# Attention and expert tiles in one stream: Q and K made two blocks ahead, x normalized in batches inside the stream

## The edit

Three things move. Q and K of block b + 2 (with their transposes) are made in the softmax half of block b, and their strips are loaded at the start of the max half of b + 1; before, Q and K of b + 1 were made in the max half of b and loaded at its end. Only the first 16 rows of tokens' tiles (blocks 0 to 3) are normalized ahead of block 0; batches 1, 2 and 3 (four blocks each) are normalized, transposed and given their gate logits inside the max halves of blocks 0, 1 and 3. The first expert tile of a block is transposed and multiplied up at the end of the softmax half before it. The eight early max units keep their number but sit in other slots, the sorted arrays are two instead of three and are cleared at other places, and the outputs of tiles have four buffers instead of two.

```diff
-SHARE = (0, 7, 6, 7, 6, 7, 6, 7, 6, 7, 6, 7, 6, 7, 0, 0)
+SHARE = (0, 6, 6, 6, 5, 7, 7, 7, 7, 7, 7, 7, 7, 6, 0, 0)
 FIRST = tuple(sum(SHARE[:b]) for b in range(NB + 1))
-assert FIRST[NB] == NTILE
+assert FIRST[NB] == NTILE and TILE0[1] in FIRST
...
-PAIR_AT = (0, 1, 4, 5)
-TURN_AT, Q_AT, K_AT, RECIP_AT = 0, 2, 3, 2
-EARLY = (0, 2, 4, 6, 1, 3, 5, 7)
-EARLY_AT = (1, 3, 5, 7, 8, 10, 12, 14)
-WO_AT, V_AT = 4, 9
-COMBINE = {("M", 5): (0,), ("M", 6): (1,), ("M", 7): (2,), ("M", 8): (3,),
-           ("M", 11): (4,), ("S", 11): (5,), ("M", 12): (6,), ("S", 12): (7,), ("M", 13): (8,), ("S", 13): (9,),
+PAIR_AT = (0, 1, 2, 3, 4)
+RECIP_AT, MT1_AT = 3, 5
+EARLY = (0, 1, 2, 3, 4, 5, 6, 7)
+EARLY_AT = (1, 2, 5, 6, 7, 10, 11, 12)
+V_AT, TURN_AT, WO_AT, Q_AT, K_AT = 2, 4, 6, 9, 12
+XG_AT, UP_AT = 14, 15
+LN_IN = {0: 1, 1: 2, 3: 3}
+ROUTE_IN = {2: 1, 4: 2}
+GATES_IN = {0: 0, 2: 1, 4: 2}
+SLOTS = (0, 1, 0)
+COMBINE = {("M", 6): (0,), ("M", 7): (1,), ("M", 8): (2,), ("M", 9): (3,),
+           ("M", 11): (4, 5), ("M", 12): (6, 7), ("M", 13): (8, 9),
            ("M", 14): (10, 11), ("S", 14): (12,), ("M", 15): (13,), ("S", 15): (14, 15)}
 MIX_AT = (((2, 6, 9),), ((0, 1, 2), (6, 8, 10)))
-SEND = {("S", 1): 6, ("M", 2): 12, ("S", 2): 7, ("M", 3): 12, ("S", 3): 7, ("M", 4): 4}
-ROUTE_IN = (None, 1, 2)
-FIRST_GATHER = {("S", 4): 0, ("S", 10): 4}
+SEND = {("S", 2): 8, ("M", 3): 8, ("S", 3): 8, ("M", 4): 8, ("S", 5): 6, ("S", 6): 5, ("S", 7): 5}
+FIRST_GATHER = {("M", 5): 0, ("S", 10): 4}
...
                     store_o(b - 1, 1)
-                    store_m(b, 0)
+                    if b + 1 < NB:
+                        load_qk(b + 1)
                     load_num(b - 1)
-                    load_m(b, 0)
-                for i in range(STEPS):
-                    if 0 < i < len(qs):
+                for i in range(1, STEPS):
+                    if i == mt0_at(b):
+                        store_m(b, 0)
+                    if i == MT1_AT + 1:
+                        store_m(b, 1)
+                    if i <= len(qs) - 1:
                         after_tile(qs[i - 1])
+                    if i == mt0_at(b) + 1:
+                        load_m(b, 0)
+                    if i == RECIP_AT and b > 0:
+                        store_r(b - 1)
                     if i == RECIP_AT + 1 and b > 0:
-                        store_r(b - 1)
-                    if i == Q_AT and b + 1 < NB:
-                        store_q(b + 1)
-                    if i == K_AT and b + 1 < NB:
-                        store_k(b + 1)
-                    if i == K_AT + 1:
-                        if b > 0:
-                            load_r(b - 1)
-                        if b + 1 < NB:
-                            load_qk(b + 1)
-                if b == 0:
-                    store_m(b, 0)
-                    load_m(b, 0)
+                        load_r(b - 1)
+                load_m(b, 1)
             def soft_half(b):
                 qs = tiles_of(b)
-                store_m(b, 1)
                 if len(qs):
                     after_tile(qs[-1])
-                load_m(b, 1)
                 for c in COMBINE.get(("S", b - 1), ()):
                     store_out(c)
                 load_residual(b)
                 store_o(b, 0)
+                if b + 2 < NB:
+                    store_q(b + 2)
+                    store_k(b + 2)
+                if FIRST[b + 1] == TILE0[1]:
+                    for q in range(TILE0[1], TILE0[1] + XB):
+                        load_xg(q)
                 for c in COMBINE.get(("M", b), ()):
...
-            load_x(0)
-            for dst, src in ((cols[:, 0:1], bq), (cols[:, 1:2], bk), (cols[:, 2:3], blp), (bv_col[:, :], bv),
-                             (raw[:, 0, :], wq), (raw[:, 1, :], wk), (raw[:, 2, :], wv), (raw[:, 3, :], wl),
-                             (raw[:, 4, :], wlp)):
-                sp.dma_start(dst, src).then_inc(w_in, 16)
-            for k in range(1, 4):
-                load_x(k)
-            clear(0)
-            sp.wait_ge(strips_stored, 128)
+            load_first_x(0)
+            for dst, src in ((raw[:, 0, :], wq), (raw[:, 1, :], wk), (raw[:, 4, :], wlp), (cols[:, 0:1], bq)):
+                sp.dma_start(dst, src).then_inc(w_first, 16)
+            for b in range(1, 4):
+                load_first_x(b)
+            load_x(1)
             store_q(0)
             store_k(0)
+            sp.wait_ge(strips_stored, 32)
             load_qk(0)
+            clear(0)
+            store_q(1)
+            store_k(1)
+            load_qk(1)
+            max_half(0)
+            load_x(2)
+            sp.wait_ge(dve_const, 5)
             sp.dma_start(wrec[:, :, B2:REC], b2_rows[:, :].unsqueeze(1).broadcast_to((E, P, D))).then_inc(wrec_stored, 16)
-            clear(1)
             sp.wait_ge(wrec_stored, WREC_DMAS)
-            max_half(0)
             for q in range(WB):
                 load_w(q)
+            soft_half(0)
             for q in range(XB):
                 load_xg(q)
-            clear(2)
-            soft_half(0)
-            for b in range(1, NB):
+            max_half(1)
+            clear(1)
+            load_x(3)
+            soft_half(1)
+            for b in range(2, NB):
                 max_half(b)
                 soft_half(b)
...
+            def send_some(n, batch):
+                for i in range(n):
+                    send(next(sends))
+                    if batch is not None and i < 4:
+                        rstd_of(4 * batch + i)
...
-                for i, q in enumerate(qs):
-                    if i == 0:
-                        take_xg(q)
-                    gelu(q)
-                    if i + 1 < len(qs):
-                        take_xg(q + 1)
+                for i in range(STEPS):
+                    if b == 0 and 0 < i < 5:
+                        store_record(2 * i - 2)
+                        store_record(2 * i - 1)
+                    if b in LN_IN and 3 <= i < 7:
+                        take_xTf(4 * LN_IN[b] + i - 3)
+                    if b in LN_IN and 1 <= i < 5:
+                        ln1_apply(4 * LN_IN[b] + i - 1)
+                    if i < len(qs):
+                        gelu(qs[i])
+                        if 0 < i < len(qs) - 1:
+                            take_xg(qs[i + 1], a_ps)
+                if b == 0:
+                    act.dma_start(wrec[:, :, B1:B2].rearrange("e p c -> p e c"),
+                                  b1t.rearrange("p (e c) -> p e c", e=E)).then_inc(wrec_stored, 16)
             def soft_half(b):
+                ahead_of = tiles_of(b + 1) if b + 1 < NB else ()
+                if b == 0:
+                    act.wait_ge(cleared[0], 16)
                 for n in range(UNITS):
                     softmax_exp(b, n)
-                if b == ROUTE_IN[-1]:
-                    act.wait_ge(gates_step, 1)
-                    nc.scalar.activation(dm[:, :], dm[:, :], ACT.Exp, scale=1.0 / TEMP).then_inc(gexp_ready, 1)
-            for k in range(4):
-                ln1_apply(k)
-                if k == 0:
-                    store_records()
-                for b in range(4 * k, 4 * k + 4):
-                    take_xTf(b)
+                    if n in (XG_AT, UP_AT) and len(ahead_of):
+                        take_xg(ahead_of[n - XG_AT], b_ps)
...
+                batch = LN_IN.get(b)
                 for i in range(STEPS):
-                    if i == 0 and k:
-                        a_free = turn_xg(qs[0], a_free)
-                    if i == (0 if b > 0 else 5):
-                        b_free = make_mT(b, 0, b_ps, b_free)
+                    if i == mt0_at(b):
+                        b_free = make_mT(b, 0, b_free)
+                    if i == MT1_AT:
+                        b_free = make_mT(b, 1, b_free)
                     for n in units.get(i, ()):
                         for m in (n, n + 1):
                             if b > 0 and m < len(EARLY) + 2:
                                 pe.wait_ge(exp_done, (b - 1) * UNITS + UNITS - 1 + m % 2)
                             elif b == 0 and m < 2:
-                                pe.wait_ge(xTf_ready, NB)
+                                pe.wait_ge(xTf_ready, 4)
                             else:
                                 pe.wait_ge(max_done, b * UNITS + m - 1)
                             max_scores(b, m, s_ps[:, m % 2])
-                    if b + 1 < NB:
-                        if i == Q_AT:
-                            b_free = make_q(b + 1, b_free)
-                        if i == K_AT:
-                            b_free = make_k(b + 1, b_free)
-                    if i < k:
-                        up(qs[i], None if i else (max_done, b * UNITS + len(EARLY)))
-                    if i + 1 < k:
-                        a_free = turn_xg(qs[i + 1], a_free)
-                    if i == TURN_AT and b + 1 < NB:
-                        b_free = make_xT(b + 1, b_free)
+                    if 0 < i < k:
+                        up(qs[i], None)
```

(149 more changed lines are left out.)

292 lines of the change are left out of this document (169 added, 123 removed).

## The computation

```python
xn = layernorm(x)                                  # x: 32 x 256 x 128
q = heads(xn @ Wq + bq)                            # 16 heads of 8
k = heads((xn @ Wk + bk) @ Wl + bl)
v = heads((xn @ Wv + bv) @ Wl + bl)
attn = softmax(q @ k.T * scale) @ v
a = merge(attn) @ Wo + bo
logits = (xn @ gate_w + gate_b) / 0.9              # 8 experts, the best two are kept
p = softmax(where(top2, logits, -inf))
moe = sum_e p[e] * (gelu(xn @ w1[e] + b1[e]) @ w2[e] + b2[e])
out = x + a + (layernorm(moe) * ln_g + ln_b)
```

## The kernel as it stood

| what | value |
|---|---|
| timed runs | median 1125.57 us (1117.72 to 1130.4, 3 runs) |
| profiled execution | 1128.79 us, span 1127.0 us |
| granted TensorE clock, mean | 0.808 of full |
| busy: TensorE / VectorE / ScalarE / GpSimd | 860.2 / 639.6 / 465.6 / 357.7 us |
| matmuls, weight loads | 7129 each |
| DMA | 204.19 MB, 181 GB/s mean |

### Profiler output for the unedited kernel

How to read it: one execution, slowest core, us unless ns; L and a number is a source line. 1 busy time by engine, 2 the same in 40 slices (tenths; PEclk the granted TensorE clock), 3 DMA queues, 4 the chain that set the end, 5 groups by cost and what they waited for, 6 DMA issues and landing times.

```text
span 1127.0 us, 19281 instructions
## 1 busy us (share of the span) xinstructions
PE 860.2 (76%) x7129; PEld 627.9 (56%) x7129; DVE 639.6 (57%) x1226; ACT 465.6 (41%) x757; POOL 357.7 (32%) x356
## 2 busy tenths in 40 slices
PE   2448658887889889886888689897888868975862
PEld 2447336665675748574666658474755736733431
DVE  5355526675636456463737474553636646576772
ACT  1032233544545444543545454554443523622231
POOL 1047100263747170403101010006035044354753
PEclk9555559998998989796989999896986967965556
DMA  8861653848394755637282736556382652724322
GB/s 266 248 210 43 223 171 119 291 131 302 124 321 161 237 195 187 237 134 249 95 300 94 272 109 217 194 185 217 126 281 76 202 200 84 245 79 173 103 60 86
DMA packets 122933, 204.19 MB, mean 181 GB/s; under 512 B 20504, under 2 KB 71832, under 8 KB 118680
## 3 DMA queue, kind: packets, MB, share of 16 engines
q1 hardware_dynamic: 108104, 183.19, 47.3%
q0 software_dynamic: 8192, 16.79, 4.9%
q10 hardware_dynamic: 6544, 2.98, 1.2%
HBM read 124.00 MB, written 81.02 MB: 182 GB/s over the span
## 4 chain that ended last, share of the span: by engine, by line
PE 45%; DMA 16%; DVE 13%; SPq 12%; issue 7%; ACT 5%; POOL 2%; POOLq 0%; ACTq 0%; DVEq 0%
PE ab_ps L1123 11%; DMA Ks<-k_dram 10%; PE c_ps L1146 8%; PE ab_ps L1156 6%; PE s_ps L1110 5%; DVE mx L818 5%; PE c_ps L1092 3%; DMA xs_dram<-zeros 2%; PE ab_ps L984 2%; ACT prob L599 2%; SPq L300 2%; PE ab_ps L1072 2%; SPq L263 2%; DVE ysb L832 2%; SPq L266 2%
## 5 line engine op out<-in xcount | busy, mean ns | idle before, releaser
L599 ACT ACTIVATE prob<-s_ps 128x1024 f32<-128x1024 f32 x256 | 248.6, 1023 | 306.8 <-PE s_ps L1110 300.2
L818 DVE TENSOR_REDUCE mx<-c_ps 128x4 f32<-128x1024 f32 x120 | 146.8, 1223 | 123.4 <-PE c_ps L1092 122.1
L592 ACT ACTIVATE h<-c_ps,rec_buf 128x256 f32<-128x256 f32 x340 | 137.2, 471 | 190.5 <-PE c_ps L1146 190.4
L1123 PE MATMUL ab_ps<-prob,V 128*16 128x256 f32 x2048 | 182.4, 488 | 1.7 <-DVE mT L826 1.0
L1146 PE MATMUL c_ps<-xgT,w_buf 128*128 128x256 f32 x680 | 170.2, 394 | 15.4 <-ACT xgT L583 15.4
L489 POOL TENSOR_TENSOR num<-num,rden 128x512 f32<-128x512 f32 x16 | 20.2, 1263 | 476.2 <-DMA rden<-r_dram 476.2
L1156 PE MATMUL ab_ps<-rec_buf,h 128*128 128x128 f32 x1360 | 167.6, 276 | 1.8 <-DVE q_hl L795 1.8
L1156 PEld LDWEIGHTS ab_ps<-rec_buf,h 128*128 128x128 f32 x1360 | 159.7, 192 | 4.7 <-ACT h L592 2.2
L818 DVE TENSOR_REDUCE mx<-s_ps 128x4 f32<-128x1024 f32 x136 | 159.3, 1215 | 1.4 <-PE s_ps L1092 1.0
L465 POOL DMA_INDIRECT xs_dram<-xn,dest x128 | 123.2, 963 | 84.4 <-DVE dest L770 47.0
L1146 PEld LDWEIGHTS c_ps<-xgT,w_buf 128*128 128x128 f32 x680 | 126.8, 193 | 40.0 <-ACT xgT L583 18.1
(11 more groups left out here) (145 smaller groups left out, 855.2 us busy)
## 6 DMA issues: line engine op xcount, KB each, us to landing
rec_buf<-wrec SPq DMA_DIRECT2D x85, 322.0 KB
w_buf<-in_w SPq DMA_DIRECT2D x85, 256.0 KB
Qs<-q_dram SPq DMA_DIRECT2D x16, 1024.0 KB, 6.9
Ks<-k_dram SPq DMA_DIRECT2D x16, 1024.0 KB, 9.2
o_dram<-o_sb SPq DMA_DIRECT2D x32, 512.0 KB
q_dram<-q_hl SPq DMA_DIRECT2D x48, 256.0 KB
k_dram<-k_hl SPq DMA_DIRECT2D x48, 256.0 KB, 3.2
xg<-xs_dram SPq DMA_DIRECT2D x85, 128.0 KB, 3.4
```

What stands on the lines that cost most here:

```text
L592: nc.scalar.activation(h[:, q % 2, c, :], c_ps[:, c // 2, c % 2 * TS:(c % 2 + 1) * TS], ACT.Gelu, bias=rec_buf[:, q % WB, B1 + c:B1 + c + ...
L599: nc.scalar.activation(prob[:, n % PSLOTS], s_ps[:, n % 2], ACT.Exp, scale=SCALE).then_inc(exp_done, 1)
L818: nc.vector.tensor_reduce(mx[:, 2 * s:2 * s + 2, 4 * g + j:4 * g + j + 2].rearrange("p u j -> p j u"), banks.rearrange("p j (u k) -> p j u ...
L1123: last = nc.tensor.matmul(a_ps[rows, s * SEQ:(s + 1) * SEQ], V1[:, b % 2, 2 * s + u, 4 * j + g, :], prob[:, (2 * m + j // 2) % PSLOTS, j % ...
```

## On the chip

New time over old: 1.0172, so slower.

The changed kernel took 1145.15 us (median of 4 runs, 1139.57 to 1149.12), against 1126.56 us before (4 runs). The ratio is 1.0172, 95% interval 1.0125 to 1.0218: slower by 1.7%, where 992 us was forecast. The profiled execution took 1139.57 us.

What follows compares the result with a forecast made beforehand. TensorE was taken to set the steady-state time, losing time once a block; 1125.6 - 90 (Ks wait) - 50 (start) + 10 (normalization) gave about 995 us, put at 992 for possible further low-clock savings, range 950 to 1050 us.

Steps and rivals of the forecast that it cites:

- The step on the Ks wait: In each softmax half, TensorE's wait for Ks (76.6 us) plus 50 us of lost clock, 127 us, of which 90 credited.
- 4 us a block: Behind the Ks wait, low clock was counted at about 4 us a block, 50 us over 13 blocks.
- 37 us for all that would wait in the changed stream: Softmax half: 90 of 127 us credited, for crowded products, splits and transposes sharing one PSUM bank, and other waits coming up.
- The start: Ahead of block 0: its softmax half would begin near 105 us instead of 155.7 us, a gain of 50.
- 10 given back by the normalization inside the max halves: Max halves of blocks 0, 1 and 3: moved normalization costs about 5 us each beyond the start's share, 10 us given back.
- The rival that was named: Sync engine serves expert tiles' loads late, stalling 13 max halves some 12 us each, about 1145 us; slower by over 1%: 0.04.

## Afterwards

### Why the prediction was wrong

**The main cause.** The eight max units that are made early stand in slots 1, 2, 5, 6, 7, 10, 11 and 12 of the softmax half after the change, and stood in 1, 3, 5, 7, 8, 10, 12 and 14 before. That line alone is worth more than four times the 18.6 us by which the kernel became slower. With the old slots put back, the changed kernel took 1062.9 us in place of 1145.15. With the new slots put into the kernel before, once its strips were loaded ahead, it went from 1032.8 to 1121.2 us. The two runs come from opposite ends, and say 82 and 88 us (84 for the second by the ratios to the kernel before, 0.9946 and 0.9200).

**How it acts.** All early units share one score buffer, and VectorE's reduction of one takes 1.22 us. When TensorE comes to the next unit before that reduction is done, it stops; it works in program order, so the products with V and the next scores, which need no such buffer, stop behind it. Neighbouring slots alone do not do it. Of the five neighbouring pairs of the new slots two stop TensorE in a steady half, where little of its own work lies between or VectorE comes late from other work: 0.78 us in slot 6, behind the split of the transposed x, and 2.08 us in slot 11, behind the split of Q. VectorE is also late with its copy of `o_sb` behind the bunch 5, 6, 7, so that the product with V stops for 1.42 us. In such a half TensorE is idle for 5.3 us; with the old slots the stops at the score buffer are 0.86 and 0.66 us, the one for `o_sb` is gone, and the idle time is 2.4 us.

Then the clock is taken away: after the stop of 1.42 us, 16 matmuls that had taken 1.06 us took 1.91. Idle time and clock have like parts: that half is 24.7 us long with the old slots and 30.4 with the new ones, a difference of 2.9 us of idle time and 2.8 us of longer busy time for the same matmuls. Why some stops cost clock and others not was not found: with Q and K moved back to the max half a stop of 1.42 us in the same place was followed by 16 matmuls in 1.06 us; no stop of 0.78 us had come before that one. Which of the two bunches (5, 6, 7 or 10, 11, 12) costs more was not tried.

**The step on the Ks wait: right in kind, its size right by luck.** The prediction held that TensorE lost time in each block by a wait for the strips of Q and K, and clock behind it, and gave 127 us as the worth of both, of which it credited 90. With the strips loaded ahead in the kernel before and little else moved (each block then works on the Q and K of the one before it), the time fell from 1124.5 to 1032.8 us, by 92 us. So 92 us was the worth of the wait with its clock, and not 127: in blocks 6 to 10 a softmax half lost 5.6 us of idle time, where the wait had been 7.2, and 3.1 us of busy time, where 4 us a block had been counted for the clock; blocks 1 to 4 together won only 16 us. That 90 lies so near to 92 is chance, since the 37 us were taken off for something else. The softmax halves became 20.1 us long on average, with 0.7 us of low clock. The Trainium skill, in "TensorE: Matmul & The Clock Gate", section "HAM oscillation — how this bites in real kernels", describes this pattern, a wait for DMA in each tile that makes the tile begin on the lower clock; the granted clock of 0.52 for 13 us after the wait that ended at 460 us, and of 1.00 in most of the softmax halves once the wait was gone, agree with it.

**What failed: 37 us for all that would wait in the changed stream.** The prediction took 37 us off for the products and splits of Q and K that crowd the softmax half and for other waits that come up, and had no term for the new order of the slots. The runs put 82 to 88 us on the early slots and 55 us on the pairs at the start of the max half (below). The crowding is real, but no run prices it alone: with Q and K put back into the max half, still two blocks ahead, the kernel took 1133.4 us in place of 1145.15, only 12 us less; softmax halves shrank by 6.4 us and max halves grew by 6.3, of which the moved matmuls are 2.3 us each. It also adds to the cost of the bunches: without the splits beside them the waits at the score buffer were 18.6 us in place of 40.9. But it is not needed for them. In the kernel before with the strips ahead, where Q and K are split in the max half, the new slots still made 44.5 us of such waits and cost their 84 to 88 us. The order in which two engines come to a buffer was never priced.

**A second missed term: 55 us at the start of the max half.** The change takes the first expert tile out of step 0 and leaves a pair of the block's own max units there. With the pair of step 1 behind it, nothing lies between them, so TensorE waits 1.51 and 0.63 us for VectorE, and the next product takes 3.39 us in place of 1.99. With the pairs at steps 1 to 4 the changed kernel took 1090.4 us. It is the same mechanism on another buffer: a use too soon after the one before. This is smaller than the early slots, but mending it alone would also have made the changed kernel the faster one.

**The start was sized nearly well, its price was not.** Forecast was a gain of 50 us ahead of block 0, by softmax half 0 beginning at 105 us for 155.7, and 10 us given back by the normalization inside the max halves. The 155.7 was misread: that half began at 132.8 us, and at 155.7 us only its second eight units got their maxima. It began at 91.2 us after the change, and ended 40 us earlier (130.3 for 170.3). But blocks 1 to 4 took 286.9 us with the normalization in them and 250.9 us when the later batches were normalized ahead, so what was given back was 36 us, and at the end of block 4 both kernels stood at 417 us. That kernel with normalization ahead took 1171.9 us, since its softmax half 0 ended 61 us later: its own chain there needed 6.1 us a block, where the kernel before had needed 22.6 us for twelve; whether an equally tight chain ahead would beat the normalization in the stream stays open.

**The rival that was named did not happen.** The prediction's way to a slower kernel, about 1145 us, gave the right time for a wrong reason: loads of the sync engine that come late, for 12 us in each of 13 max halves. TensorE waited 6.9 us in all for rows of tiles after the change, and not for weights.

Summed, the measured pieces are -92 (the wait), +82 (early slots), +55 (own pairs), -40 (start) and +36 (normalization in the stream), or +41 us, against 18.6 measured. They were taken from different kernels and overlap, so the 22 us between are not explained. One overlap can be seen: with the old slots put back, blocks 1 to 4 took 256.5 us, so that some 30 of the 82 us lie there, in the same blocks as the 36. No run joined the old slots with the moved pairs, and none tried the first tile's new place or the other order of `EARLY` alone.

### What to carry to other kernels

When a change frees an in-order engine of a wait, go through its new program slot by slot, and ask of each buffer whether its last reader is done by the time the engine comes back to it. Count the work of both engines between two uses: what the first engine does in between, and what the reader, in order too, has to do before it comes to this buffer. Here the reading took 1.2 us, and the stops were 0.8 to 2.1 us. Price such a stall at more than its length, since in the half that was compared here the clock behind it cost as much again. And take a tuned order of slots as a change of its own, to be measured alone, when it comes in the same patch as a move of data.

### What the runs showed of the hardware

The granted clock of TensorE fell not only behind the waits of 4 to 9 us for Ks, but behind stops of 1.4 to 2.1 us: groups of 16 matmuls went from 1.06 to 1.91 us. These are the upper and the lower of its two levels, 2.4 and 1.2 GHz. The Trainium skill, in "TensorE: Matmul & The Clock Gate", section "Terms", puts the penalty of a throttled stretch at its length times the share of the clock that is withheld, half of it here; the trace agrees roughly, with 0.85 of 1.91 us, or 45%. Not every such stop is followed by a fall, as said above. A half whose stops were 0.86 us at most kept the full clock throughout and took 24.7 us, and one with the same matmuls and stops of 0.78, 1.42 and 2.08 us did not, and took 30.4.

A reduction of 128x1024 scores took VectorE 1.22 us, and a copy of 128x512 took 0.69 us.
